# Where the |w| sums of a ternary FFN are computed: one weight chunk in each of attention's first 90 steps, fewer in the stages behind it

**Trace summary.** How to read it: one execution, slowest core, us unless ns; L and a number is a source line. 1 busy time by engine, 2 the same in 40 slices (tenths; PEclk the granted TensorE clock), 3 DMA queues, 4 the chain that set the end, 5 groups by cost and what they waited for, 6 DMA issues and landing times.

```text
span 2866.2 us, 47914 instructions; the slowest of 8 cores (2830.7 to 2866.2 us)
## 1 busy us (share of the span) xinstructions
PE 2688.1 (94%) x15812; PEld 1356.8 (47%) x15812; DVE 1725.0 (60%) x2839; ACT 1575.8 (55%) x2212; POOL 382.1 (13%) x503
## 2 busy tenths in 40 slices
PE   3897999999978998799999999999999999999998
PEld 2444666666644544344444444444444444444443
DVE  4656888888763544766677773222777777752222
ACT  1456777777652544577677763333455555552332
POOL 0003333322331111011011000011100000001110
PEclk9998999999998999899999999999999999999999
DMA  8998999999999997799988968776655555565664
GB/s 207 247 226 159 206 201 203 202 200 180 195 211 278 291 283 224 219 291 273 269 272 275 279 182 260 209 220 191 202 174 175 176 177 177 177 199 178 200 202 139
DMA packets 444560, 618.50 MB, mean 216 GB/s; under 512 B 318608, under 2 KB 318608, under 8 KB 437408
## 3 DMA queue, kind: packets, MB, share of 16 engines
q1 hardware_dynamic: 399776, 454.69, 59.8%
q0 software_dynamic: 38640, 139.25, 18.6%
q10 hardware_dynamic: 5904, 21.50, 2.6%
HBM read 513.38 MB, written 37.75 MB: 192 GB/s over the span
## 4 chain that ended last, share of the span: by engine, by line
PE 76%; DMA 9%; ACT 4%; DVE 3%; issue 3%; SPq 2%; DVEq 1%; POOL 1%; ACTq 0%; POOLq 0%
PE ps L1726 33%; PE ps L1769 21%; PE ps L781 5%; DMA stg<-w_p 3%; DMA gb<-w_p 3%; PE ps L575 2%; PE ps L713 2%; PE ps L565 2%; SPq L386 2%; PE ps L664 2%; PE ps L668 1%; PE ps L621 1%; PE ps L624 1%; PE ps L681 1%; PE ps L683 1%
## 5 line engine op out<-in xcount | busy, mean ns | idle before, releaser
L1450 ACT ACTIVATE stg<-stg,cst,tcol 128x1024 int32<-128x1024 f32 x528 | 630.0, 1234 | 387.1 <-DMA stg<-w_p 384.2
L1543 DVE TENSOR_SCALAR wreg<-stg 128x1024 f16<-128x1024 int32 x528 | 359.4, 691 | 569.3 <-ACT stg L1450 488.7
L1726 PE MATMUL ps<-BBh,wreg 128*128 128x512 f16 x2816 | 643.0, 381 | 25.7 <-ACT ps L1465 17.1
L1726 PE MATMUL ps<-tb,wreg 128*128 128x512 f16 x2112 | 486.1, 379 | 0.8 <-DVE wreg L1555 0.5
L1726 PEld LDWEIGHTS ps<-BBh,wreg 128*128 128x128 f16 x2816 | 275.6, 98 | 362.5 <-issue 35.1
L1769 PE MATMUL ps<-wreg,h_lo 128*128 128x512 f16 x1792 | 388.1, 379 | 0.0
L1726 PEld LDWEIGHTS ps<-tb,wreg 128*128 128x128 f16 x2112 | 206.6, 98 | 252.2 <-issue 6.4
L1769 PEld LDWEIGHTS ps<-wreg,h_lo 128*128 128x128 f16 x1792 | 175.3, 98 | 211.4
L931 ACT ACTIVATE P<-ps,stat 128x512 bf16<-128x512 f32 x256 | 162.1, 684 | 172.5 <-DVE stat L1143 164.6
L781 PE MATMUL ps<-wo,ot 128*128 128x512 bf16 x1024 | 233.5, 387 | 17.2 <-ACT ot L956 13.5
L1769 PE MATMUL ps<-wreg,BBh 128*128 128x512 f16 x1024 | 222.3, 379 | 0.0
(11 more groups left out here) (140 smaller groups left out, 3542.1 us busy)
## 6 DMA issues: line engine op xcount, KB each, us to landing
stg<-w_p SPq DMA_DIRECT2D x528, 512.0 KB, 6.3
ga<-w_p POOLq DMA_DIRECT2D x88, 512.0 KB, 7.0
gb<-w_p SPq DMA_DIRECT2D x60, 512.0 KB, 5.2
ob<-w_p POOLq DMA_DIRECT2D x45, 512.0 KB, 10.8
xs<-x SPq DMA_DIRECT2D x16, 1024.0 KB, 9.1
gb<-w_o SPq DMA_DIRECT2D x32, 512.0 KB, 5.3
xo<-x SPq DMA_DIRECT2D x16, 1024.0 KB, 14.1
x_new<-xo SPq DMA_DIRECT2D x16, 1024.0 KB, 8.8
```

The costliest lines, as they stand in the source:

```text
L1450: e.activation(stgi[J % NSTG], stg[J % NSTG][:, :], AF.Relu, bias=cst[:, 2:3], scale=tcol[:, m:m + 1]).then_inc(s_rnd, 1)
L1543: e.tensor_scalar(dst, stgi[J % NSTG], 2.0, -1.0, op0=OP.min, op1=OP.add).then_inc(s_wq, 1)
L1726: ins = e.matmul(o, w[:, kc * 128:(kc + 1) * 128], x[:, :, kc * 128:(kc + 1) * 128], start=(fresh and kc == 0), stop=(kc == 7), skip_group ...
```

**Timings so far.**

| | |
|---|---|
| time, three runs | 2870.61, 3022.68, 3265.87 us |
| profiled execution | 2867.78 us |
| span of its slowest core | 2866.2 us (cores 2830.7 to 2866.2) |
| TensorE busy | 2688.1 us, 94% |
| VectorE busy | 1725.0 us, 60% |
| ScalarE busy | 1575.8 us, 55% |
| attention steps 0 to 89 | about 255 to 680 us |
| output stage | about 880 to 1142 us |
| loads of the FFN's \|w\| chunks | 1172.0 to 1644.4 us |

**Task.**

```python
def _quantize(w):
    gamma = jnp.mean(jnp.abs(w))
    return jnp.clip(jnp.round(w / (gamma + EPS)), -1.0, 1.0)
def _bitlinear(x, w):
    return jnp.matmul(x, _quantize(w).T)
...
x1 = _bitlinear(x, w1)
x2 = _bitlinear(x, w2)
hidden = jax.nn.sigmoid(x1) * x2
return _bitlinear(hidden, w3)
...
x = x + attn(layernorm(x), ...)
x = x + ffn(layernorm(x), w1, w2, w3)
```

**Change tried.** The 30 attention steps divisible by three, which had no chunk, get one; so attention sums 90 chunks, the output stage 60 (4 a tile) and the FFN 73, two in each unit from 2 on. The stores of BBh are cut from 8 of 2048 columns to 16 of 1024 columns, each behind every second chunk's load from the eighth on instead of every fourth. The semaphore of these stores is waited for at 256 instead of 128.

```diff
-ATT_STEPS = [s for s in range(90) if s % 3 != 0]
+ATT_STEPS = list(range(90))
 N_ATT = len(ATT_STEPS)
-OUT_PER_TILE = 5
+OUT_PER_TILE = 4
 N_OUT = OUT_PER_TILE * 15
...
     for u in range(2, 44):
-        n = 3 if u % 5 in (1, 3) else 2
-        out[u], left = left[:n], left[n:]
+        out[u], left = left[:2], left[2:]
     return out
...
-SPILL_AFTER = list(range(8, 40, 4))
+SPILL_AFTER = list(range(8, 40, 2))
...
             def spill(t):
-                i, c = divmod(t, 4)
-                e.dma_start(xt1_hbm.ap()[i, :, c * 2048:(c + 1) * 2048],
-                            BBh[:, (4 + t) * 2048:(5 + t) * 2048]
+                i, c = divmod(t, 8)
+                e.dma_start(xt1_hbm.ap()[i, :, c * 1024:(c + 1) * 1024],
+                            BBh[:, (8 + t) * 1024:(9 + t) * 1024]
                             ).then_inc(s_sp, 16)
...
-            e.wait_ge(s_sp, 128)
+            e.wait_ge(s_sp, 256)
```

**Estimate beforehand.** TensorE was taken to set the pace in the first 90 attention steps. 2867.8 + 10 (attention) - 4 (output stage) - 5 (FFN) gave about 2869 us, 8 in 10 within 2848 to 2900.

**After the run.** New time over old: 1.0196, so slower.

Median of the kernel after: 2947.8 us (2917.63 to 3106.85, 4 runs), before 2946.64 us (2868.13 to 3265.87, 4 runs). Some executions of both kernels run with one die at a lower clock, which lifts both medians; the others took 2868.13 and 2870.61 us before and 2917.63 and 2918.24 us after, 48.6 us more, and their ratio is put at 1.0196, 95% interval [1.0161, 1.0231]. So the kernel became slower, by 1.6 to 2.3%; whether by more than 2% stays open. The profiled execution took 2918.24 us, against 2867.78 before.

A forecast was written before the change was run, and what follows sets the result against it.

The forecast's parts named there:

- the term for attention: First 90 attention steps: 28 or so more loads in SyncE's queue make transposes sometimes late, 5 to 15 us, 10 summed.
- the way to slower: Attention: DMA engines full, 30 loads cost about 100 us if none hidden, giving 2960 us; slower by over 2%: 0.07.
- ScalarE has room: Attention: ScalarE's 39 us of added chunk work fits into 95.0 us of waiting for VectorE's maximum.
- what is given back: Fewer chunks on ScalarE shorten TensorE's waits for its copies: 4 us in the output stage, 5 in the FFN.
- the stores: Sixteen stores of BBh in place of eight move the same bytes: no change.
- the lead: Attention, rival raised after the measurement: chunks land slightly late with two buffers and ScalarE delays exponentials; no chance given.

**Why the prediction missed.**

The forecast was 2869 us with a range of 2848 to 2900, from +10 in attention, -4 in the output stage and -5 in the FFN. The kernel took about 2918 us; the ratio to the time before was 1.0196 [1.0161, 1.0231]. Stage times below are means of the 8 cores.

**The main cause is the bytes of the 30 extra chunks in attention.** There the DMA engines already carry the transposes of P at a share above 1, and the rate hardly rises when more is asked of them: 199 GB/s before, 210 after, from 255 to 680 us. The first 90 steps took 432.1 us before and 484.7 after. With 29 of the extra loads cut from 512 KB to 8 KB, and all issues and sums kept, they took 438.4 us; with 256 KB, 454.5. From 300 to 680 us core 6 moved 76.56 MB before and 77.13 MB after, 15 chunks more and 13 transposes fewer. The 30 chunks are 15.7 MB; paid for with 52.6 us, that is about 300 GB/s (an estimate from these two numbers, and 350 by a second run of the same attention code, 476.9 us). Plain loads moved at 298 GB/s in the output stage before the change, from 900 to 1100 us. So the added chunks cost about what such loads take by themselves, and little of it was hidden.

**The step that failed** is the term for attention: it priced SyncE's queue, "On average it fits, in bursts it won't", at 10 us, and had nothing for the DMA engines' own time; the stage lost 52.6. It counted the issue time of 28 loads, 18 us, against 23.3 us in which the queue waited for work, and counted nothing for the transposes' own time in that queue. That time isn't fixed. From 300 to 650 us the median transpose held the queue for 3.7 us before (core medians averaged), 4.2 after, 3.9 with the extra loads at 256 KB and 3.7 with them at 8 KB: it moved with the bytes and not with the number of issues. So the queue's free time was no measure of room. Cutting the bytes and keeping the issues recovered 46.3 us; for the issue slots, which the forecast counted, and ScalarE's added sums together some 6 us are left, less than the 7.8 us by which two runs of the same attention code differ.

**The mechanism was named, as the way to slower, but as unlikely.** The prediction said that the DMA engines are full in attention and that 30 chunks would cost about 100 us with nothing hidden, 3.4 us each; it gave 0.07 to any loss over 2%. Measured, a chunk cost 1.75 us (52.6 over 30). The price was about double, probably since it took the chunks' part of the busy share as time that nothing else could use; no run tests that. The mechanism got no term in the sum: a DMA share of 1.12 beside 201 GB/s, with 0.65 and 124 GB/s where no chunk was loaded, should have carried it and not a side sentence.

**Right: ScalarE has room.** It was to take the added sums without cost. With 29 of the 30 cut to a 64th, and all loads whole, the first 90 steps still took 478.7 us, 6 less. The sums fit into time in which ScalarE had waited for VectorE.

**Right in kind, undersized: what is given back.** The output stage fell from 290.3 to 284.5 us (4 expected) and the FFN's first pass from 548.2 to 535.0 (5 expected); on core 1, the slowest before, the pass fell from 555.3 to 534.3. The waits that the prediction named are gone: TensorE's for the copy of attention's output (ot) in the output stage was 5.7 us before and is 0.7, that for ScalarE's copy in the FFN was 9.7 and is 0.4. After the change all cores take 534 to 536 us for the pass and TensorE is busy 200.00 of 200.00 us from 1300 to 1500, so in that stretch it has no gap left to close. Without these 19 us the mean core would have lost 59 us instead of 40.

**Right: the stores.** Cutting them into 16 pieces was to change nothing. With the stores in 8 pieces again, and the rest of the change kept, the FFN's first pass took 535.7 us, and in 16 pieces 535.0.

**Not the lead either.** ScalarE's new wait for chunks, 80 us as the mean of the cores from 300 to 650 us, looks like the cause and is only where the shortage showed. With a third chunk buffer, so that each load starts a step earlier, it fell to 0.8 us, TensorE's wait for transposes rose from 13.8 to 38.9, ScalarE's from 0 to 21.4, and the kernel was as slow, 1.0205 times before [1.0161, 1.0249].

**How much is waiting, and what stays open.** Of the 52.6 us that the first 90 steps lost, 35.5 are gaps: TensorE was idle 20.6 us in them before and 56.1 after. The other 17.1 us are products that took longer, 428.6 us of busy time in place of 411.5 for as many matmuls. The granted clock (1.00 stands for 2.4 GHz; below it part of the time went at 1.2 GHz) fell from 1.00 to 0.98 in these steps, on core 0 from 0.99 to 0.96. Both went with the bytes: with the extra loads at 8 KB TensorE was idle 24.8 us and busy 413.6, at a clock of 1.00. So the lower clock came along with the loss and is no cause beside the bytes. How much of the 17.1 us is the clock, no run separates, and none shows why these steps took 586.5 us when ScalarE instead of SyncE issued the chunk loads, with the same bytes.

**What to carry to other kernels.**

Before moving loads into a stage, take its DMA rate and share. Where the share is already at 1 or above and TensorE waits soon after, expect each added byte to be paid for in time, whoever waits for it; a free compute engine, or free time in the issuing queue, doesn't help. A fair first price here was the bytes over the rate that plain loads reach elsewhere in the same kernel. A wait that a deeper buffer removes may come back at the other user of the same engines; count transfers per time, not waits. The 30 chunks cost less in the stages after attention: taking them out there gave back 19 us (0.4 us a chunk in the output stage, 0.9 in the FFN), and putting them into attention cost 52.6.

**What the runs showed of the hardware that I had not expected.**

- Transposes and plain loads from two queues were far worse than from one: with the chunk loads issued by ScalarE behind each sum, the slowest core moved 158 GB/s from 300 to 650 us (mean of the cores 171, against 210), a transpose landed after 13.2 us and a chunk after 10.8 (7.3 and 5.1 in one queue), and the kernel took 1.0591 times the time before [1.054, 1.0641].
- A DMA transpose's time in the issuing queue moved with the bytes on the engines: medians of 3.7 us before and 4.2 after as the mean of the cores, 3.7 again with the extra loads at 8 KB, and up to 15.8 us for one transpose on core 6 after the change.
- Engines that a profile shows as full can still differ in rate by what they carry: 201 GB/s at a share of 1.12 in attention and 290 at 0.95 in the output stage, both on core 1 before the change. The Trainium skill, "DMA: Bandwidth & Descriptors", section "Latency and other measured facts", gives 261 GB/s for a DMA transpose with a non-contiguous middle dimension, measured on one kernel. Here no stretch has transposes alone; mixed with loads from one queue they stayed below that, at 199 to 214 GB/s as the mean of the cores from 300 to 650 us. The output stage's row, core 1 from 900 to 1100 us:

```profile
900.00:1100.00 200.00, 192.29 (x1175) 98.32 (x1173) 98.21 (x158) 92.88 (x161) 32.73 (x62) 0.98 0.95 290
```
